# A transformer kernel whose turn loop is written out on every engine

## The edit

The four hardware loops go; Python writes out all 50 turns. `it` is then always a number, so every wait is on a constant, and the conditions of the weight splits are decided when the program is written. The loops of SyncE and of the expert part stay. The same edit is made on all four engines:

```diff
-def may_change(it):
-    return it == 1 if isinstance(it, int) else True
-def at_layer_change(eng, it):
-    return nullcontext() if isinstance(it, int) else eng.If(((it + 1) & (GROUPS - 1)) < 3)
-def second_turn_of_layer(eng, it):
-    return nullcontext() if isinstance(it, int) else eng.If(((it + 7) & (GROUPS - 1)) < 1)
-def last_turn_of_layer(eng, it):
-    return eng.If((it & (GROUPS - 1)) > GROUPS - 2)
-def not_last_layer(eng, it):
-    return eng.If(it < TURNS - GROUPS)
+def second_turn_of_layer(it):
+    return it < TURNS and it % GROUPS == 1
+def last_turn_of_layer(it):
+    return it < TURNS - 1 and it % GROUPS == GROUPS - 1
...
                 # tensor, scalar, gpsimd and vector alike
-                for it in range(START):
+                for it in range(TURNS + 2):
                     turn(it)
-                with nc.Fori(START, TURNS, engines=bass.OrderedEngineSet([pe.engine]), hint_back_edge=True) as it:
-                    turn(it)
-                turn(TURNS)
-                turn(TURNS + 1)
...
                         # vector (scalar alike, with wqkv_high)
-                        if j == 3 and may_change(it):
-                            with at_layer_change(dve, it):
-                                with second_turn_of_layer(dve, it):
-                                    split_w1(it)
-                                if not isinstance(it, int):
-                                    with last_turn_of_layer(dve, it), not_last_layer(dve, it):
-                                        layer = ((it >> 3) + 1).with_bounds(min_val=0, max_val=LAYERS - 1)
-                                        tables(dve, layer)
-                                        for c in range(6):
-                                            wqkv_low(dve, layer, c)
+                        if j == 3 and second_turn_of_layer(it):
+                            split_w1(it)
+                        if j == 3 and last_turn_of_layer(it):
+                            tables(dve, it // GROUPS + 1)
+                            for c in range(6):
+                                wqkv_low(dve, it // GROUPS + 1, c)
```

More of the change, by code:

```diff
@@ L890, in split_w1 @@
                     act.wait_ge(w1_loaded, (layer + 1) * 16)
-                    if not isinstance(it, int):
+                    if it >= GROUPS:
                         key = ("up", 3, 5)
@@ L1034, in turn @@
                             gelus(it, j)
-                        if j == 3 and may_change(it):
-                            with at_layer_change(act, it):
-                                with second_turn_of_layer(act, it):
-                                    split_w1(it)
[L1039 to L1042, removed]
-                                        for c in range(6):
-                                            wqkv_high(act, (it >> 3) + 1, c)
+                        if j == 3 and second_turn_of_layer(it):
+                            split_w1(it)
+                        if j == 3 and last_turn_of_layer(it):
+                            b = a_ring.bank(("qkv", 3, 3))
+                            act.wait_ge(a_full[b], a_ring.nth(("qkv", 3, 3), it))
+                            for c in range(6):
+                                wqkv_high(act, it // GROUPS + 1, c)
                         if runs(it, j, QK_LAG):
```

## What the kernel has to compute

```python
for i in range(DEPTH):                                   # 6 layers, x is 128 samples x 32 tokens x 128
    x = attn_layer(shift_tokens(x), Wqkv[i], q_scale[i], k_scale[i], Wo[i]) + x
    x = ffn_layer(shift_tokens(x), ln_g[i], ln_b[i], W1[i], b1[i], W2[i], b2[i]) + x

def attn_layer(x, Wqkv, qs, ksc, Wo):                    # 16 heads of 64, window of 32 tokens
    q, k, v = split_heads(x @ Wqkv)
    q, k = rotary(l2norm(q) * qs, l2norm(k) * ksc)
    return merge_heads(local_attention(q, k, v)) @ Wo
def ffn_layer(x, g, bln, W1, b1, W2, b2):                # 341 hidden
    a, gate = jnp.split(layernorm(x, g, bln) @ W1 + b1, 2, -1)
    return a * jax.nn.gelu(gate, approximate=False) @ W2 + b2
```

## The kernel as it stood

| what | before |
|---|---|
| median of 3 runs | 3175.47 us (3173.91 to 3175.68) |
| the profiled execution | 3170.64 us, span 3168.5 us |
| mean granted clock | 0.985 |
| PE busy | 2987.8 us (94%) |
| DVE busy | 2569.2 us (81%) |
| POOL busy | 2340.4 us (74%) |
| ACT busy | 2011.9 us (63%) |
| instruction fetches, queue q8 | 528 packets, 8.65 MB |
| turn in the loop, 1407.74 to 1464.01 us | 56.27 us, PE busy 54.63, DVE 48.05 |
| turn with a change of layer, 1227.25 to 1291.67 us | 64.42 us, PE busy 57.62, DVE 52.24 |

### One profiled run, no edit

The page is one execution under the profiler, slowest core; times in us unless marked ns, Lnnn a source line. Parts: engine busy times, 40 slices in busy tenths (PEclk is TensorE's granted clock), DMA queues, the critical chain, the costliest instruction groups (busy, mean ns, idle before and its releaser), DMA issues. The chain is left out here.

```text
span 3168.5 us, 149079 instructions
## 1 busy us (share of the span) xinstructions
PE 2987.8 (94%) x61920; PEld 2328.1 (73%) x61920; DVE 2569.2 (81%) x4192; ACT 2011.9 (63%) x3915; POOL 2340.4 (74%) x2485
## 2 busy tenths in 40 slices
PE   8999799999999999999999999999999999999995
PEld 6777577777777776777777777777777777777774
DVE  6666688888888888888888888888888888888883
ACT  4444467666676676666766766666667676676663
POOL 2222498888787887887877878887788887788881
PEclk9999899999999999999999999999999999999997
DMA  3000000000000000000000000000000000000000
GB/s 118 0 0 0 20 8 3 3 3 3 10 30 3 3 3 3 10 29 3 3 3 3 10 30 3 3 3 3 24 16 3 3 3 10 5 3 3 3 3 28
DMA packets 9143, 33.23 MB, mean 10 GB/s; under 512 B 1310, under 2 KB 3100, under 8 KB 7708
## 3 DMA queue, kind: packets, MB, share of 16 engines
q1 hardware_dynamic: 8172, 24.23, 2.2%
q10 hardware_dynamic: 432, 0.26, 0.0%
HBM read 22.39 MB, written 2.10 MB: 8 GB/s over the span
## 5 line engine op out<-in xcount | busy, mean ns | idle before, releaser
L1097 POOL TENSOR_TENSOR rcos<-rcos,rsin 128x512 f32<-128x512 f32 x768 | 967.2, 1283 | 6.2 <-DVE rsin L1167 6.0
L1105 POOL TENSOR_TENSOR rcos<-rcos,rn 128x1024 f32<-128x1024 f32 x384 | 732.2, 1907 | 0.2
L1167 DVE TENSOR_TENSOR rcos<-psum,tab 128x512 f32<-128x512 f32 x768 | 530.8, 691 | 220.0 <-ACT sq L903 110.1
L903 ACT ACTIVATE sq<-psum 128x512 f32<-128x512 f32 x768 | 459.1, 598 | 326.4 <-PE psum L715 305.3
L713 PE MATMUL psum<-wqkv_hi,xs_hi 128*128 128x512 f32 x1152 | 544.0, 472 | 27.9 <-DVE wqkv_lo L232 9.0
L1167 DVE TENSOR_TENSOR rsin<-psum,tab 128x512 f32<-128x512 f32 x768 | 522.9, 681 | 0.0
L725 PE MATMUL psum<-ident_sb,rcos 128*128 128x128 f32 x3072 | 474.5, 277 | 0.8 <-DVE x L1209 0.7
L1174 DVE TENSOR_REDUCE ss<-sq 128x16 f32<-128x1024 f32 x384 | 464.2, 1209 | 0.0
L715 PE MATMUL psum<-wqkv_hi,xs_lo 128*128 128x512 f32 x1152 | 459.7, 399 | 0.0
L714 PE MATMUL psum<-wqkv_lo,xs_hi 128*128 128x512 f32 x1152 | 457.1, 397 | 0.0
L725 PEld LDWEIGHTS psum<-ident_sb,rcos 128*128 128x128 f32 x3072 | 370.5, 141 | 109.4 <-issue 29.7
(11 more groups left out here) (118 smaller groups left out, 5094.3 us busy)
## 6 DMA issues: line engine op xcount, KB each, us to landing
wqkv_sb<-wqkv_dram SPq DMA_DIRECT2D x6, 1536.0 KB, 6.3
wout_sb<-wout_dram SPq DMA_DIRECT2D x6, 512.0 KB, 3.6
out_dram<-xin SPq DMA_DIRECT2D x8, 256.0 KB, 2.0
w_sb<-w_dram SPq DMA_DIRECT2D x6, 341.0 KB, 6.5
xin<-xT_in_dram SPq DMA_DIRECT2D x1, 1792.0 KB, 11.4
w_raw<-wi_dram SPq DMA_DIRECT2D x5, 256.0 KB, 2.7
w_raw<-wo_dram SPq DMA_DIRECT2D x5, 256.0 KB, 3.0
w_sb<-w_dram SPq DMA_DIRECT2D x6, 128.0 KB
```

The costliest lines, as they stand in the source:

```text
L903: nc.scalar.activation(sq[:, c, :], psum[:, b, :], ACT.Square).then_inc(sq_done, 1)
L1097: last = nc.gpsimd.tensor_tensor(c[:, :, own], c[:, :, own], s[:, :, other], ALU.add)
L1105: nc.gpsimd.tensor_tensor(t, t, rn[:, (j - 1) % 2, HEADS * qk:HEADS * (qk + 1)].unsqueeze(2).to_broadcast([P, HEADS, HD]), ALU.mult).then_ ...
L1167: last = nc.vector.tensor_tensor(dst.rearrange("p (h e) -> p h e", e=HD), src, tab[:, t:t + 1, :].to_broadcast([P, 8, HD]), ALU.mult)
```

## A guess before measuring

The prediction took TensorE to set the pace. Its terms, -45 - 11 - 12 + 86 = +18 us, were trimmed to +15 because some stops would fall where TensorE waits anyway, giving 3190 us, range 3150 to 3215.

## Measured

The edit cost 4.4% of the run time.

The written-out kernel takes 3315.21 us (median of 4, 3303.06 to 3324.91) against 3174.69 us (3173.82 to 3175.68) for the kernel before, measured beside it: a ratio of 1.0441, 95% interval 1.0402 to 1.0479. That is 140.5 us slower, above the range of the prediction.

A forecast was written before the change was run, and what follows sets the result against it.

The forecast's parts named there:

- TensorE sets the pace: In the layers TensorE takes 56.3 us a turn, busy about 54.7, against VectorE's 48; its idle time lengthens the whole.
- the microsecond-long stop of each turn of the loop in project_out: Gaps at line 786, 45.1 us in all, were taken as TensorE running out of instructions, and would vanish in their present form.
- written-out copies shift against the fetches: In the loop one tile of four is hit every turn; written out, the hits wander and are sometimes longer.
- 1.9 us a turn, 45 x 1.9 = 86 us: Instruction stops expected in TensorE's 45 new written-out turns, adding 86 us.
- The gain of 11 us at TensorE's loop edges: At each loop edge TensorE's weight load comes 0.24 us late; over 45 edges 11 us would go.
- The gain of 12 us by VectorE's branches: Half of TensorE's 20.8 us wait for VectorE's add into x, with short unlisted waits, would go: about 12 us.
- The way to "not slower": Written-out copies stall only 1 us a turn, as the loop does, so other gains remain: 3144 us; faster by over 0.2%: 0.30.
- -45: The loop's unexplained gaps at line 786 in project_out, 45.1 us, counted as vanishing in their present form.

## Looking back

### Why the prediction was wrong

The forecast was 3190 us, slower by 15 us, range 3150 to 3215; measured were 3315.21 us, slower by 140.5 us. The main cause of the outcome is that TensorE's written-out code runs dry at the edges of its 256-instruction fetch blocks, which now wander through the turn and fall into its densest runs ("issue" stops of 138.3 us between 600 and 3050 us, where there were 49.7), and that its clock halves behind many of these stops (51.0 us more of busy time). With TensorE alone put back into its loop the kernel took 3154.58 us; with it alone written out, 3340.05 us; fully written out, but with every turn starting at one chosen place of a block, 3148.14 us, and at a badly chosen one, 3426.36 us.

Point by point:

- That TensorE sets the pace, and that its idle time goes straight into the end: right. Its idle time grew by 88.6 us and its busy time by 51.0, and the span by their sum.
- That the microsecond-long stop of each turn of the loop in project_out is TensorE running out of instructions and no cost of the loop: right. Moving the loop by a chosen number of places removed it (3132.23 us) or made two of it (3238.04 us), with the same instructions in it.
- That written-out copies shift against the fetches, so that the hits wander: right. All 79 long stops that no semaphore explains sit at one place modulo 256, and a turn is 2576 instructions, 16 over ten blocks.
- The size of that term, "1.9 us a turn, 45 x 1.9 = 86 us": this is the step that failed. The stops between 600 and 3050 us add up to 138.3 us in about 40.5 turns of 60.5 us, 3.4 us a turn, so 153 us. The 1.9 were read from turns 1 and 2 and the last quarter of turn 0, which were already written out. With a shift of 16 instructions a turn it takes 16 turns to pass through the pattern; two or three turns are one corner of it, and turns 1 and 2 a mild one (1.7 us). An edge costs 2 us or more at the ends of the scores of the second and the fourth tile. Turns 1 and 2 met only the last corner of one of these windows, with 1.29 us; the last quarter of turn 0 met the other in full, with 2.22 us, and the 1.9 gave that stop little weight.
- A term was missing: the clock. The sum kept TensorE's busy time fixed; it grew from 2987.8 to 3038.8 us, since after stops of some 2 us the granted clock went to its half level (79 us of half clock before, 190 after). The kernel before showed this too, in its layer changes: a stretch of 7 us, soon behind waits of 1.81 and 2.96 us that end at 791.72 and 796.76 us, had a granted clock of 0.80 (the third figure from the end):

```profile
799.00:806.00 7.00, 7.00 (x39) 4.69 (x30) 4.69 (x9) 4.22 (x8) 5.35 (x5) 0.80 0.01 2
```

- The gain of 11 us at TensorE's loop edges: the right size, another cause. The time across a turn's edge, from the start of the first of the six matmuls that end a turn to the start of the ninth in the next, adds up over 45 edges to 198.4 us in the kernel before and to 188.6 with TensorE alone written out, so 9.8 us were there to gain. But with all loops kept and TensorE's only moved within its block it is 189.3 to 189.6 us. So this too was placement, and not the branch back or the registers.
- The gain of 12 us by VectorE's branches: too low, if all of it is VectorE's. Writing out the three other engines gained 17 us with TensorE in its loop and 25 us with it written out; no run takes the three apart.
- The way to "not slower", at most as many stops as in the loop and 3144 us: it exists, but only if the turns are aligned (3148.14 us). Left to fall where it will, the code doesn't do this.

With the term at its measured size, 45 x 3.4 = 153 us, and 51 us for the clock, the sum of the prediction reads -45 - 11 - 12 + 153 + 51 = +136 us, where 140.5 were measured.

What stays open: with the loop moved to the bad place the stops were 1.0 us each, with the written-out turns at a place that cuts nearly the same instructions 2.3 us. The packets show where the difference lies. In the loop the fetch of the missing block began 1.5 us before TensorE ran dry, in the written-out code 0.35 us before (medians of 79 and 75 stops); from its start to the next matmul it took 2.4 and 2.6 us. So the block in the loop is fetched hardly any faster, but asked for earlier. What makes it so isn't shown by any run, nor why one alignment in the attention of the first tile costs 4 us.

### What to carry to other kernels

An "issue" gap inside a run of equal instructions can be a fetch that came late, as it was here. Count the engine's instructions between such gaps: if the distances in straight code are multiples of 256, code placement is a cost of its own. Where a loop has one such gap per pass, try first to move the loop's head within its block (here 39.5 us gained, where writing out the loops lost 140.5).

Before a loop on the densest engine is written out, take its instructions per pass modulo 256 and price every alignment, not the two or three turns that happen to be written out already. Write out the engines that aren't dense (here 17 us gained), and leave the dense one in a loop or align each turn.

### What was not expected of the hardware

- A block edge costs nothing in most of the turn and up to 2.6 us in a dense run (4 us at one place). Of the 1260 matmuls of a turn, edges at roughly one in six lose a microsecond or more.
- The other three engines' loops hardly fetch: q14 had 11 packets with them looped and 102 with them written out, with no loss that can be seen (3154.58 us with TensorE alone in its loop, 17 us under the kernel before).
- Stops of 2.3 to 2.6 us, twice in a turn, brought the mean granted clock to 0.957 and added 93 us of busy time (3093.9 against 3000.5 at the good place); stops of 1.0 us in the same parts of the turn added 14 us.
